# When GpSimd may begin a shared pass, how many node parts lie in a seam, and where four more blocks run

**Profile.** One profiled execution on the slowest core, in us unless ns is written; L12 is line 12 of the kernel. 1 busy time (PEld: TensorE's weight loads), 2 busy tenths in 40 slices (PEclk: granted clock), 3 DMA queues, 4 the chain that ended last, 5 costly groups with the idle time before them and its releaser, 6 DMA issues.

```text
span 3869.5 us, 74505 instructions
## 1 busy us (share of the span) xinstructions
PE 3155.1 (82%) x20774; PEld 2500.3 (65%) x20774; DVE 3097.5 (80%) x12882; ACT 2643.2 (68%) x7801; POOL 2572.0 (66%) x2650
## 2 busy tenths in 40 slices
PE   5778867777999999999888899989998999767000
PEld 2345546665888887777787666667777999656000
DVE  8969979997999999899899855568777888899100
ACT  0047769997888888899777777767776666699100
POOL 6757778884777776777477665645553666577576
PEclk9979989998999999999999999999999999998555
DMA  1056636564222222455355466657776776455332
GB/s 26 1 151 187 186 98 213 213 213 150 78 73 78 78 78 73 145 159 161 119 168 163 134 220 216 215 176 261 266 266 203 233 223 223 141 178 167 110 97 79
DMA packets 326131, 601.52 MB, mean 155 GB/s; under 512 B 71214, under 2 KB 99687, under 8 KB 325722
## 3 DMA queue, kind: packets, MB, share of 16 engines
q1 hardware_dynamic: 249434, 469.25, 36.0%
q0 software_dynamic: 76288, 127.51, 12.0%
HBM read 314.08 MB, written 283.99 MB: 155 GB/s over the span
## 4 chain that ended last, share of the span: by engine, by line
PE 49%; DVE 18%; POOL 13%; issue 10%; DMA 4%; ACT 4%; POOLq 0%; SPq 0%; DVEq 0%; ACTq 0%
PE ps L1563 8%; PE ps L1652 7%; PE ps L1510 7%; PE ps L1630 7%; PE ps L1709 4%; POOL node_put L582 3%; POOL rows L594 3%; POOL xin L594 3%; PE ps L1744 3%; POOL out_dram L713 2%; DVE bn L933 2%; PE ps L1725 2%; PE ps L1724 2%; PE ps L1669 2%; DVE agg L1118 2%
## 5 line engine op out<-in xcount | busy, mean ns | idle before, releaser
L594 POOL DMA_INDIRECT rows<-state,rows_of_src x588 | 557.5, 948 | 276.6 <-issue 156.4
L594 POOL DMA_INDIRECT rows<-lap,rows_of_lap x392 | 371.6, 948 | 258.6 <-issue 103.2
L660 POOL DMA_INDIRECT looked<-node_table,look_idx x392 | 372.2, 950 | 113.0 <-issue 103.5
L630 POOL TENSOR_TENSOR y<-xin,c0h 128x512 f32<-128x512 f32 x245 | 313.7, 1281 | 164.1 <-DVE y L1072 64.0
L1118 DVE TENSOR_TENSOR_SCAN agg<-same,agg,ps 128x512 f32<-128x512 uint8 x288 | 366.1, 1271 | 55.8 <-PE ps L1669 50.5
L1652 PE MATMUL ps<-V,hT 128*128 128x128 f32 x3136 | 401.4, 283 | 1.6 <-ACT hT L1345 1.6
L1630 PE MATMUL ps<-yTc,G02c 128*128 128x512 f32 x784 | 384.0, 609 | 20.2 <-DVE y L1025 15.2
L933 DVE BATCH_NORM_STATS2 bn<-y 128x6 f32<-128x128 f32 x1764 | 374.2, 274 | 24.6 <-POOL y L630 24.6
L1652 PEld LDWEIGHTS ps<-V,hT 128*128 128x128 f32 x3136 | 376.7, 197 | 13.7 <-ACT hT L1345 2.1
L1510 PEld LDWEIGHTS ps<-ident,y 128*128 128x128 f32 x1960 | 237.5, 144 | 194.7 <-issue 171.6
L1563 PE MATMUL ps<-ws_sb,yTb 128*128 128x128 f32 x1960 | 279.6, 287 | 82.0 <-DVE y L1072 78.7
(11 more groups left out here) (286 smaller groups left out, 8951.6 us busy)
## 6 DMA issues: line engine op xcount, KB each, us to landing
state_h<-hb SPq DMA_DIRECT2D x98, 512.0 KB, 5.8
xin<-in_x_dram SPq DMA_DIRECT2D x196, 256.0 KB
out_dram<-outb SPq DMA_DIRECT2D x196, 256.0 KB
xe<-state SPq DMA_DIRECT2D x196, 256.0 KB
state<-outb SPq DMA_DIRECT2D x98, 256.0 KB
state<-oe SPq DMA_DIRECT2D x98, 256.0 KB
h_pre<-hb SPq DMA_DIRECT2D x49, 512.0 KB, 3.3
rows<-in_edge_attr_10x_dram SPq DMA_DIRECT2D x48, 320.0 KB
```

Source lines behind the costliest of these rows:

```text
L594: gp.indirect_dma_start(out=dest[:, at, k, 0:width], out_offset=None, in_=table_, in_offset=bass.IndirectOffsetOnAxis(ap=index[:, c:c + 1] ...
L630: gp.tensor_tensor(y0[:, g.b], xin[:, g.r if p == "nodes" else g.b], all4(c0h[:, :]), ALU.add)\
L660: gp.indirect_dma_start(out=looked[:, c, 2 * j:2 * j + 2], out_offset=None, in_=node_table, in_offset=bass.IndirectOffsetOnAxis(ap=look_id ...
```

**Timings so far.**

| | before |
|---|---|
| median of 3 runs | 3867.77 us (3867.59 to 3872.48) |
| profiled execution | 3871.31 us |
| its span in the profile | 3869.5 us |
| busy PE / DVE / ACT / POOL | 82% / 80% / 68% / 66% of the span |
| stretch alone, 1000 to 1200 us: busy PE / DVE / POOL | 197.48 / 198.37 / 144.76 of 200 us |
| pass `T1`, 2230 to 2530 us: busy PE / DVE / POOL | 300.00 / 156.87 / 183.01 of 300 us |
| pass `L2`, 1910 to 2180 us: busy PE / DVE / POOL | 237.59 / 269.00 / 207.14 of 270 us |

**Task.**

```python
x = layernorm(x + L0(x, edge_attr, dst))        # x + MLP(segment sum of the edge attributes)
x = layernorm(x + L1(x, edge_weight, src, dst)) # (x Ws + mean of weighted neighbours Wn) / 2
x = layernorm(x + L2(x, src, dst))              # relu(x ws + segment_sum((x wn)[src], dst))
x = layernorm(x + L3(x, src, dst))              # two Chebyshev convolutions, K = 3, with relu between
```

**Modification.** Four more blocks run alone (91 instead of 87), and each of the six seams has three node parts instead of five; the passes' own shares of parts are as before. All 392 lookups are done in the stretch alone. Within a pass, TensorE, VectorE and ScalarE signal `seam` behind their last edge work instead of behind the last node part; SyncE signals once the pass's stores have landed, ahead of the last turn's node parts, and raises a new semaphore `stored`. From `L2` on, GpSimd begins a pass on `stored` (and TensorE's last sum) alone, without waiting for the other engines' `seam`. In `L2` the edge weights are now computed behind VectorE's last edge work.

```diff
-ALONE = 87
+ALONE = 91
+LAST_WORK = {"PE": {"L1": QUADS, "L2": QUADS, "T1": QUADS, "T2": QUADS + 1, "LH": QUADS, "LA": QUADS},
+             "DVE": {"L1": QUADS + 1, "L2": QUADS + 1, "T1": QUADS - 1, "T2": QUADS + 1, "LH": QUADS, "LA": QUADS + 1},
+             "ACT": {"L1": QUADS + 2, "L2": QUADS + 2, "T1": QUADS, "T2": QUADS + 1, "LH": QUADS, "LA": QUADS + 2}}
-SEAM_PARTS = 5
+SEAM_PARTS = 3
-LOOKS_ALONE = 352
-LOOKS_LATER = 2 * TILES - LOOKS_ALONE
+LOOKS_ALONE = 2 * TILES
...
 # SyncE, merged_pass
                 for c in range(QUADS + TAIL[p]):
                     turn(Turn(c))
+                    if c == QUADS + TAIL[p] - 1:
+                        oe_st.wait_all(sp, p)
+                        if p in more_st.n:
+                            more_st.wait_all(sp, p)
+                        sp.sem_inc(stored, 1)
+                        leave(sp)
                     for q in PLAN.after(p, Turn(c)):
                         node_part(q)
-                oe_st.wait_all(sp, p)
-                if p in more_st.n:
-                    more_st.wait_all(sp, p)
                 if p == MERGED[-1]:
                     out_st.wait_all(sp, "nodes")
-                leave(sp)
+                    sp.sem_inc(stored, 1)
...
 # GpSimd, merged_pass
-                enter(pool, p)
+                if p == "L1":
+                    enter(pool, p)
+                else:
+                    before = MERGED[MERGED.index(p) - 1]
+                    summed.wait(pool, before, Turn(QUADS - 1))
+                    pool.wait_ge(stored, MERGED.index(p))
                 for c in range(LEAD):
                     rows_of(Turn(c))
                     node_part(PLAN.seam[p][c])
-                for q in PLAN.seam[p][LEAD:]:
-                    node_part(q)
                 for c in range(QUADS + TAIL[p]):
                     rows_of(Turn(c + LEAD))
-                    if p in ("L1", "L2"):
-                        half = LOOKS_LATER // 2
-                        look([LOOKS_ALONE + (half if p == "L2" else 0) + n for n in dealt(half, c, QUADS + TAIL[p])])
+                    if c == QUADS - 1:
+                        leave(pool)
                     for q in PLAN.after(p, Turn(c)):
                         node_part(q)
-                leave(pool)
...
 # VectorE, merged_pass (ScalarE and TensorE alike, each with its own LAST_WORK)
                     turn(Turn(c))
+                    if c == LAST_WORK["DVE"][p]:
+                        if p == "L2":
+                            index_weights()
+                        leave(dve)
                     for q in PLAN.after(p, Turn(c)):
                         node_part(q)
-                if p == "L2":
-                    index_weights()
-                leave(dve)
```

More of the change, by code:

```diff
@@ L32 @@
 MERGED = ("L1", "L2", "T1", "T2", "LH", "LA")
+LAST_WORK = {"PE": {"L1": QUADS, "L2": QUADS, "T1": QUADS, "T2": QUADS + 1, "LH": QUADS, "LA": QUADS},
+             "DVE": {"L1": QUADS + 1, "L2": QUADS + 1, "T1": QUADS - 1, "T2": QUADS + 1, "LH": QUADS, "LA": QUADS + 1},
+             "ACT": {"L1": QUADS + 2, "L2": QUADS + 2, "T1": QUADS, "T2": QUADS + 1, "LH": QUADS, "LA": QUADS + 2}}
 TAIL = {"L1": 4, "L2": 4, "T1": 2, "T2": 3, "LH": 2, "LA": 4}
-SEAM_PARTS = 5
+SEAM_PARTS = 3
 SHARE = {"L1": 53, "L2": 53, "T1": 51, "T2": 52, "LH": 51, "LA": 52}
 LEAD = 3
-LOOKS_ALONE = 352
-LOOKS_LATER = 2 * TILES - LOOKS_ALONE
-assert TILES == 4 * QUADS and QUADS % 2 == 1 and LOOKS_ALONE >= TILES
+LOOKS_ALONE = 2 * TILES
+assert TILES == 4 * QUADS and QUADS % 2 == 1
 assert PARTS * ALONE + sum(SHARE.values()) + SEAM_PARTS * len(MERGED) == NODE_PARTS
@@ L307, in gnn_kernel @@
             sem(n) for n in ("edges_in", "as_float", "listed", "put_zeroed", "code_put", "codes_in"))
-        seam, padded = sem("seam"), sem("padded")
+        seam, padded, stored = sem("seam"), sem("padded"), sem("stored")
         def enter(eng, p):
@@ L1435, in merged_pass @@
                     turn(Turn(c))
+                    if p == "L2" and c == LAST_WORK["ACT"][p]:
+                        act.wait_ge(products_in, 1)
+                        a.activation(deg, deg, ACT.Sqrt).then_inc(astep, 1)
+                    if c == LAST_WORK["ACT"][p]:
+                        leave(act)
                     for q in PLAN.after(p, Turn(c)):
                         node_part(q)
[L1438 to L1441, removed]
             merged_pass("L1", ew_col)
@@ L1777, in merged_pass @@
                     turn(Turn(c))
+                    if c == LAST_WORK["PE"][p]:
+                        leave(pe)
                     for q in PLAN.after(p, Turn(c)):
                         node_part(q)
-                leave(pe)
             for p in MERGED:
```

**Estimate beforehand.** TensorE's way through the node parts behind its last edge work was taken to bound the seams. 28 - 5 x 6.4 - 3 - 2 = -9 us gave 3859 us, and less waiting for drained engines 3858; range 3845 to 3873.

**After the run.** Change in run time: -0.18%.

| | before | after |
|---|---|---|
| median | 3867.68 us (20 runs, 3861.95 to 3877.17) | 3862.27 us (20 runs, 3849.93 to 3871.44) |
| ratio to before | | 0.9982, 95% interval 0.9974 to 0.9989 |
| profiled execution | 3871.31 us, span 3869.5 us | 3857.33 us, span 3855.5 us |

The change makes the kernel 0.18% faster by the ratio, about 7 us; the two medians lie 5.4 us apart. The two profiled executions lie 14 us apart; 5.6 us of that is there before the change acts (the first block's output is issued at 963.30 us before and at 957.68 after, behind identical code). What follows counts from that output.

What follows compares the result with a forecast made beforehand.

Steps and rivals of the forecast that it cites:

- Four blocks alone cost 28 us: Stretch alone: four added blocks at 7.0 us each, as measured in the kernel before, add 28 us.
- Two parts fewer shorten a seam by 6.4 us, by 3 us at LA: Six seams: two parts removed save 6.4 us each, 38 us in all if parts stay the bound; LA gains only 3.
- The gathers are ready in time, since 10 of the 15.8 us that they lead by are needed: Pass starts: T2's first gather leads the sum by 15.8 us, needs some 10, so five seams give their full 6.4 us.
- The forty lookups free 25 us of GpSimd in L1 and in L2, but TensorE and VectorE fill those passes: 2 us: L1 and L2: removed lookups free some 25 us of GpSimd in each, counted as a 2 us gain since other engines fill them.
- GpSimd starts 2 to 4 us sooner on the stores alone: Pass starts: GpSimd, waiting on the stores alone, should begin its gathers 2 to 4 us sooner.
- The strongest way to the other side: Shortened seams: gathers' restart bounds them, giving 15 us against 28 added, about 3881 us; slower by over 0.2% had chance 0.15.

**Why the prediction came out near the time, and where its steps failed.**

The forecast was 3858 us, 10 us faster, with 3845 to 3873 as its range; measured were 3862.27 us, 7 us faster by the ratio (0.9982, 0.9974 to 0.9989), which is just inside the 0.2% either way to which it gave a chance of 0.31, against 0.54 for faster by more. Direction and sum came out near by luck, since two large misses cancelled. The main cause of the gain is one that the forecast counted at 2 us: taking the lookups out of L2. With that done alone to the kernel before (all 392 lookups in the stretch alone), it took 3855.94 us (0.996), 15.5 us less; with the lookups put back into the changed kernel it was no faster than before (1.0006, 0.9995 to 1.0018). Below, a pass's first sum is TensorE's first transpose of its gathered rows, a turn is the time from one quad's sum to the next one's, and the lead is the time from GpSimd's first gather to the first sum.

- **Four blocks alone cost 28 us.** Right for the blocks: one takes 7.06 us after. Less the 6.4 us of the shorter seam into L1, 21.6 us were expected until L1's first sum, and it came 23.6 us later, counted from the first block's output. That this is near hides two things: with the lookups put back it came only 16.8 us later, and the lookups, taken as free in the stretch alone, cost the other 6.8, 3.3 of it in GpSimd's longer drain behind them.
- **Two parts fewer shorten a seam by 6.4 us, by 3 us at LA.** Right on average for the seams themselves. With the new signals and the lookups alone in both kernels, going from five parts to three shortened the five seams between passes by 31.9 us, 4.2 to 7.6 each (the edge weights of L2 moved as well); with the old waits in both it was 31.0. From the kernel before to the one after it was 26.2. The seam from T1 to T2 gave 4.8, and the one into LA 6.2, of which LA lost 1.7 again.
- **The gathers are ready in time, since 10 of the 15.8 us that they lead by are needed.** This is the step that failed. It looked at the first quad's rows alone. At T2 these were in time: ScalarE weighed them without waiting for a gather. In L1 they were late (ScalarE waits 3.54 us for them, TensorE 3.10 ahead of its first sum), and so were the second and third quad's; in T2 the third quad's were (ScalarE waits 3.54 us for them). GpSimd needs 5 us of issues a quad and does node additions in between, and a lead of 15 us and more had been paying for the first turns of the pass. With 8.5 us in L1 those turns took 5.1, 8.2 and 12.4 us instead of 4.6, 6.1 and 6.1, and L1 grew by 9.0 us; T2, LH and LA gave back 2.9, 1.0 and 1.7. Where GpSimd still waited for all engines, with three parts a seam and the lookups alone, T1 too lost 7.6 us, and the kernel took 3873.31 us (1.0005), 17 us more than with five parts a seam and the same waits and lookups. That moving the parts saved 10 us was therefore wrong in sign. Taking away GpSimd's drain ahead of L1 gave its gathers 2.4 us more lead, and by the ratios the kernel was 6.6 us faster than the changed one (0.9965 against 0.9982, with intervals that overlap by a little): the lead is what L1's start hangs on.
- **The forty lookups free 25 us of GpSimd in L1 and in L2, but TensorE and VectorE fill those passes: 2 us.** Right for L1, which TensorE fills (260.00 of 260 us from 1590 to 1850 before) and which gained nothing with the lookups out. Wrong for L2, by 18 us: it fell from 275.9 to 255.5 us. VectorE's 269.00 busy of 270 us was read as its work, but from 1940 to 2140 us 14 of 200 us were waits inside one small operation (1342 ns on average in 12 blocks before, 162 ns after), most often beside a GpSimd addition. And GpSimd's 207.14 of 270 us was read as slack, while from 1940 to 2140 us all of its idle time was the 0.3 us from one indirect DMA to the next. Its queue, counted from its own rows (196 gathers at 1.253 us and 16 additions at 1.15), gives 264 us, and the gathers of L2 took 263.6. The same look at LA, where the forecast did see that GpSimd issues without a pause, was not taken at L2.
- **GpSimd starts 2 to 4 us sooner on the stores alone.** About so: behind the last sum of the pass before, T2's first gather comes at 16.6 us instead of 18.4, LA's at 14.8 instead of 17.1, LH's at 20.7 instead of 24.5, and T1's at 20.7 instead of 25.2. The early start gains about 9 us with three parts a seam (1.0005 without it, 0.9982 with it), by repairing starts that the shorter seams had spoiled, T1's above all (7.6 us). Whether it gains with five parts a seam is not settled.
- **Not priced: the edge weights ahead of the last node parts of L2.** VectorE waits 2.70 us for ScalarE in them, and TensorE then stands for 5.82 us behind VectorE, 3.21 before. The seam from L2 to T1 shrank by 2.5 us only; with three parts, the weights behind the last part and the old waits it was 37.5 us instead of 41.0. No run isolates this step.
- **The strongest way to the other side, at 3881 us,** had the right mechanism, a restart that the gathers bound, in L1 in full and elsewhere in part. It did not reach its time, as the parts did bound the seams, and as L2 paid.

The sum in its terms, from the two profiles: 23.6 to L1's first sum, less 26.2 in the seams, more 14.6 inside L1, T2, LH and LA, less 20.4 in L2, is 8.4 us less. With the lookups moved and the signals changed but five parts a seam, 87 blocks alone and L2's edge weights behind the last part, the kernel took 3849.58 us (0.9943, 0.9924 to 0.9961): moving parts out of the seams into the stretch alone, where each costs less, is the part of the change that cost.

**What to carry to other kernels.**

A seam between two pipelined passes pays twice: it drains the old pass, and it builds the lead that the new one lives on. Before work is taken out of a seam, work out when the second and third piece of input arrive, not the first alone.

An engine that issues indirect DMAs one behind the other can be the bound at 78% busy: add up its queue (issues, their gaps, what stands among them) and compare that with the length of the pass. And an engine at 99.8% busy may hold waits inside its instructions: compare the mean time of the same operation in another stretch. After the change neither GpSimd nor VectorE has a pause in L2, and no run shows which of the two would hold the pass next.

**What the runs showed of the hardware.**

- In this kernel GpSimd's indirect DMA of 128 rows is 0.95 us busy and recurs every 1.25 to 1.26 us in the stretch alone and the shared passes, for rows of 128 and of 256 floats and for lookups of two floats alike.
- A VectorE operation on 128x4 elements took 1342 ns on average in L2 before, 162 after; ten of 12 ended 0.03 us after GpSimd's 1.27 us addition beside them, and the profile counts the wait as busy time.
- GpSimd's drain behind the last lookups of the stretch alone released it 7.57 us after the last issue in all four profiles with 392 lookups there and a drain, and 4.30 us in both with 352. Without the drain the pause was 1.88 us. Why it depends on the number of lookups was not looked into.
